# The powers of a diagonal state-space mixer, formed with TensorE products and a table of steps

**Profiler page.** How to read it: one execution, slowest core, us unless ns; L and a number is a source line. 1 busy time by engine, 2 the same in 40 slices (tenths; PEclk the granted TensorE clock), 3 DMA queues, 4 the chain that set the end, 5 groups by cost and what they waited for, 6 DMA issues and landing times.

```text
span 348.3 us, 7793 instructions; the slowest of 8 cores (343.4 to 348.3 us)
## 1 busy us (share of the span) xinstructions
PE 279.1 (80%) x2464; PEld 259.4 (74%) x2464; DVE 255.4 (73%) x558; ACT 235.3 (68%) x599; POOL 55.4 (16%) x86
## 2 busy tenths in 40 slices
PE   0104223589899999999999989997999999999794
PEld 0103112578888999989899989997899999998683
DVE  3999979757676666664666567789997767779952
ACT  0999996356678877764665533998879778589200
POOL 2300000070013333310111000103344331000000
PEclk9999999999999999999999999999999999999989
DMA  5990000024549999990578620223799987423102
GB/s 152 255 237 2 0 0 2 5 74 123 171 127 270 253 247 240 249 271 12 161 207 215 203 65 2 61 63 66 146 202 214 233 202 134 102 98 122 60 3 61
DMA packets 18297, 46.23 MB, mean 133 GB/s; under 512 B 2000, under 2 KB 3152, under 8 KB 18256
## 3 DMA queue, kind: packets, MB, share of 16 engines
q0 software_dynamic: 10080, 19.93, 29.0%
q1 hardware_dynamic: 8176, 25.80, 22.8%
HBM read 45.19 MB, written 0.53 MB: 131 GB/s over the span
## 4 chain that ended last, share of the span: by engine, by line
PE 56%; ACT 19%; DVE 14%; issue 8%; DMA 1%; DVEq 1%; ACTq 0%
PE psum L94 36%; PE psum L1169 10%; ACT e_v L1249 5%; ACT m_angle L514 4%; ACT m_z L524 4%; PE psum L1188 3%; DVE e_v L1339 2%; PE psum L565 2%; PE psum L947 1%; DVE e_v L1344 1%; PE psum L602 1%; PE psum L1133 1%; DVE w_low L204 1%; PE psum L595 1%; DVE m_z L320 1%
## 5 line engine op out<-in xcount | busy, mean ns | idle before, releaser
L1249 ACT ACTIVATE e_v<-e_second,e_first 128x128 f32<-128x128 f32 x224 | 68.7, 395 | 0.0
L1339 DVE SCALAR_TENSOR_TENSOR e_v<-e_v,e_tau 128x512 f32<-128x512 f32 x64 | 46.9, 749 | 13.6 <-ACT e_v L1249 13.2
L1169 PE MATMUL psum<-e_w,w_raw 128*128 128x258 f32 x224 | 54.7, 388 | 0.0
L94 PE MATMUL psum<-x_high,w_high 128*128 128x258 f32 x176 | 50.8, 289 | 0.8 <-DVE w_low L204 0.8
L245 POOL DMA_DIRECT2D d_low<-down_rows x32 | 28.0, 876 | 138.6 <-ACT d_low L239 138.6
L94 PE MATMUL psum<-x_low,w_high 128*128 128x258 f32 x176 | 49.8, 283 | 0.0
L94 PE MATMUL psum<-x_high,w_low 128*128 128x258 f32 x176 | 49.8, 283 | 0.0
L204 DVE TENSOR_TENSOR w_low<-w_raw,w_high 128x1024 fp32r<-128x1024 f32 x31 | 37.9, 1225 | 14.1 <-ACT w_high L199 14.1
L1169 PEld LDWEIGHTS psum<-e_w,w_raw 128*128 128x128 f32 x224 | 41.4, 195 | 5.0
L199 ACT CAST w_high<-w_raw 128x1024 fp32r<-128x1024 f32 x31 | 32.5, 1051 | 12.7 <-PE psum L94 8.6
L94 PE MATMUL psum<-x_high,d_high 128*128 128x258 f32 x128 | 39.8, 311 | 0.0
(11 more groups left out here) (234 smaller groups left out, 682.0 us busy)
## 6 DMA issues: line engine op xcount, KB each, us to landing
w_raw<-weights SPq DMA_DIRECT2D x47, 512.0 KB, 5.3
d_high<-down_rows POOLq DMA_DIRECT2D x32, 256.0 KB, 5.7
d_low<-down_rows POOLq DMA_DIRECT2D x32, 256.0 KB, 5.5
w_high<-weights POOLq DMA_DIRECT2D x3, 512.0 KB, 5.5
w_low<-weights POOLq DMA_DIRECT2D x3, 512.0 KB, 13.1
out<-tokens SPq DMA_DIRECT2D x4, 129.0 KB, 3.2
m_inputs<-mix SPq DMA_DIRECT2D x1, 259.0 KB, 2.7
e_keys<-keys SPq DMA_DIRECT2D x2, 128.0 KB, 3.9
```

What stands on the lines that cost most here:

```text
L94: last = pe.matmul(out, w, v, start=start and n == 1, stop=stop and n == 3 * len(terms))
L1169: last = pe.matmul(o, stream.raw(u, part, f), self.WF[:, c % self.WS], start=start, stop=stop)
L1249: made = act.activation(self.V[:, i % self.VS, h, r], self.S2[:, y * KH + h], ACT.Identity, bias=self.S1[:, y * KH + h, rg * self.RG + r:r ...
L1339: dve.scalar_tensor_tensor(a, a, self.TAU[:, y * KH + h:y * KH + h + 1], a, ALU.is_ge, ALU.mult).then_inc(self.kept, 1)
```

**Old kernel.**

| what | value |
|---|---|
| median of 3 runs | 351.23 us (350.12 to 375.06) |
| profiled execution, its own time | 349.93 us |
| its span on the slowest core | 348.3 us |
| TensorE / VectorE / ScalarE busy, whole span | 80% / 73% / 68% |
| TensorE busy, 20 to 50 us | 7.75 of 30 us |
| VectorE busy, 20 to 50 us | 27.26 of 30 us |
| ScalarE busy, 20 to 50 us | 29.95 of 30 us |

**Task.**

```python
def _L0_tok_ref(C, log_dt, log_w_real, w_imag, L):   # 256 channels, 64 states, L = 512
    dt = jnp.exp(log_dt)
    Cc = C[..., 0] + 1j * C[..., 1]
    w = -jnp.exp(log_w_real) + 1j * w_imag
    dtA = w * dt[:, None]
    K = dtA[:, :, None] * jnp.arange(L)
    Cm = Cc * (jnp.exp(dtA) - 1.0) / w
    K = jnp.einsum('chn,hnl->chl', Cm, jnp.exp(K))
    return 2 * K.real
...
h = h + _L0_attn_ref(_layernorm(h, axis=-1), L0_attn_w_qkv, L0_attn_w_o)
h = h + _L0_ffn_ref(_layernorm(h, axis=-1), L0_ffn_Wq, L0_ffn_keys, L0_ffn_e_down, L0_ffn_e_up)
```

**Change tried.** Turns and log-decays per step are split into two rounded parts, one above the other on the partitions, and multiplied on TensorE by a table that holds 0 to 31 for each of 64 channels. The result stands in PSUM as 16 batches of 1,024 elements, three pairs of banks taking turns. For the turns, three products with one row each add a quarter turn, add a large rounding constant and take it off again, and the negated turns are added last, so that PSUM holds whole turns less turns. ScalarE reads each batch once, for a sine or an exponential. The last of the four doublings writes its products only; pairs of accumulating transposes add them. The negation of the early weights moves from ahead of the mixer's ScalarE work to behind it. The DMA descriptor space of GpSimd is set to 8,192.

```diff
-    TURN_BANKS = (4, 5, 6, 7)
     QUAD = 4
-    DVE_STEPS = 3
-    def __init__(self, core, packed, sb):
-        self.core, self.packed = core, packed
+    HALVES = CHGRP // 2
+    BATCHES = NCH // HALVES
+    PAIRS = 3
+    TURN_BANKS = (6, 7)
+    GROWN = 6
+    LAST = LEVELS - 1
...
-        self.A = sb("m_angle", [P, NCH, SPAN])
-        self.UH = sb("m_uh", [P, 2, BLOCKS, NST, 2])
-        self.M = sb("m_products", [P, 4, 2, BLOCKS // 2, NST])
-        self.K = sb("m_round", [P, CHGRP, SPAN])
+        self.R = sb("m_rotations", [P, NCH, SPAN])
+        self.UH = sb("m_uh", [P, 2, BLOCKS // 2, NST, 2])
+        self.X = sb("m_terms", [P, 2, 2, BLOCKS // 2, NST, 2])
+        self.M = sb("m_products", [P, 4, 2, BLOCKS // 4, NST])
         self.MIX = sb("m_inputs", [P, MIX_W])
+        self.STEPS = sb("m_steps", [P, CHGRP, SPAN], F32R)
+        self.ROWS = sb("m_step_rows", [1, STEP_ROWS * P + 1], F32R)
+        self.TURN = sb("m_turn_parts", [P, 2, 2, 2, P], F32R)
+        self.DECAY = sb("m_decay_parts", [P, 2, 2, P], F32R)
...
+    def pair(self, n):
+        b = 2 * (n % self.PAIRS)
+        return self.core.PS[:, b:b + 2].rearrange("p b n -> p (b n)")
     def gpsimd(self, pool):
         core = self.core
+        pool.dma_start(self.STEPS[:, :, :], self.steps).then_inc(self.steps_in, 16)
+        pool.dma_start(self.ROWS[:, :], self.step_rows).then_inc(self.rows_in, 16)
...
+    def both(self, t, rows):
+        return wide(t[rows].rearrange("p (g n) -> p g n", g=2)[:, :, :, None], [P // 2, 2, NST, 2])
+    def part(self, t, rows, j):
+        return t[rows, :, j].rearrange("p g (n r) -> p g n r", r=2)
+    def highs(self, act, t, source, done):
+        for j in range(2):
+            own = slice(j * CHGRP, (j + 1) * CHGRP)
+            last = act.copy(self.part(t, own, j), self.both(source, own))
+        last.then_inc(done, 1)
+    def lows(self, dve, t, source, highs, done):
+        dve.wait_ge(highs, 1)
+        for j in range(2):
+            own, other = slice(j * CHGRP, (j + 1) * CHGRP), slice((1 - j) * CHGRP, (2 - j) * CHGRP)
+            last = dve.tensor_tensor(self.part(t, other, j), self.both(source, own), self.part(t, own, j).bitcast(F32), ALU.subtract)
+        last.then_inc(done, 1)
     def multiply(self, dve, g):
         z = self.of_group(self.Z, g)
-        dve.wait_ge(self.decays, 1)
-        dve.wait_ge(self.rotations, g + 1)
-        dve.tensor_tensor(z, z, self.of_group(self.A, g), ALU.mult).then_inc(self.powers, 1)
+        dve.wait_ge(self.rotations, 2 * g + 2)
+        dve.wait_ge(self.decays, 2 * g + 2)
+        dve.tensor_tensor(z, z, self.of_group(self.R, g), ALU.mult).then_inc(self.powers, 1)
...
+            if k == self.LAST:
+                dve.tensor_tensor(self.X[:, 0, :, :, :, 0], wr, pr, ALU.mult)
+                dve.tensor_tensor(self.X[:, 1, :, :, :, 0], wi, pi, ALU.mult)
+                dve.tensor_tensor(self.X[:, 0, :, :, :, 1], wi, pr, ALU.mult)
+                dve.tensor_tensor(self.X[:, 1, :, :, :, 1], wr, wide(as_g(Q1)[:, :, None, :], s), ALU.mult).then_inc(self.levels, 1)
+                return
...
-        def angle_steps(steps):
-            dve.wait_ge(self.turned, 1)
-            for b in steps:
-                last = dve.tensor_scalar(self.A[:, :, b], core.PS[:, 1, 0:NCH], float(b), core.QUARTER, ALU.mult, ALU.add)
-            last.then_inc(self.dve_angles, 1)
-        def reduce_turns(g):
-            a, r = self.of_group(self.A, g), self.K[:, :, :].rearrange("p h b -> p (h b)")
-            if g:
-                dve.wait_ge(self.reduced, g)
-            else:
-                dve.wait_ge(self.dve_angles, 1)
-                dve.wait_ge(self.angles, 1)
-            dve.tensor_scalar(r, a, ROUND, None, ALU.add).then_inc(self.rounded, 1)
-            dve.wait_ge(self.rounded, g + 1)
-            dve.scalar_tensor_tensor(a, r, ROUND, a, ALU.subtract, ALU.subtract).then_inc(self.reduced, 1)
-        double(0)
-        angle_steps(range(self.DVE_STEPS))
-        double(1), double(2), double(3)
-        reduce_turns(0), reduce_turns(1)
-        for n in range(4, 8):
-            self.turned_in(dve, dve.tensor_copy, n, self.u_dve)
-        reduce_turns(2), reduce_turns(3)
+        for k in range(LEVELS):
+            double(k)
         for g in range(NGRP):
             self.multiply(dve, g)
         self.place(dve, dve.tensor_copy, 0, range(self.QUAD // 2, self.QUAD), self.mixed_dve)
-    def turned_in(self, eng, copy, n, done):
-        g, a0 = n % 2, 4 * (n // 2)
-        eng.wait_ge(self.u_turned, n + 1)
-        copy(self.U[:, g * P:(g + 1) * P, a0:a0 + 4],
-             self.core.PS[:, self.TURN_BANKS[n % 4]].rearrange("p (a h) -> p h a", a=4)).then_inc(done, 1)
     def place(self, eng, copy, half, channels, done):
...
+        def turn_in(ns):
+            for n in ns:
+                g, a0 = n % 2, 4 * (n // 2)
+                act.wait_ge(self.u_turned, n + 1)
+                act.copy(self.U[:, g * P:(g + 1) * P, a0:a0 + 4],
+                         PS[:, self.TURN_BANKS[n % 2]].rearrange("p (a h) -> p h a", a=4)).then_inc(self.u_in, 1)
+        def rotations(batches):
+            for m in batches:
+                act.wait_ge(self.turns, m + 1)
+                act.activation(self.of_batch(self.R, m), self.pair(m), ACT.Sin, bias=core.QUARTER, scale=-TWO_PI).then_inc(self.rotations, 1)
+        def decays(batches):
+            for m in batches:
+                act.wait_ge(self.exponents, m + 1)
+                act.activation(self.of_batch(self.Z, m), self.pair(self.BATCHES + m), ACT.Exp).then_inc(self.decays, 1)
         act.wait_ge(self.args, 2)
-        act.copy(self.DUP[:, 2:4], as_g(self.DR[:, :]))
+        self.highs(act, self.DECAY, self.DR, self.decay_highs)
         act.activation(self.TH[:, :], self.DR[:, :], ACT.Tanh, scale=0.5)
         act.activation(self.E0[:, :], self.DR[:, :], ACT.Exp).then_inc(self.exps, 1)
         act.wait_ge(self.args, 3)
-        act.copy(self.DUP[:, 0:2], as_g(self.ANG[:, self.ONE])).then_inc(self.dup, 1)
+        self.highs(act, self.TURN[:, 0], self.ANG[:, self.ONE], self.turn_highs)
         for k in range(LEVELS):
             act.activation(self.ER[:, k], self.DR[:, :], ACT.Exp, scale=float(SPAN << k))
+        act.wait_ge(self.turn_lows, 1)
+        act.activation(self.TURN[:, 1], self.TURN[:, 0].bitcast(F32), ACT.Copy, scale=-1.0).then_inc(self.turn_negated, 1)
+        act.wait_ge(core.const_loaded, 16)
         act.wait_ge(self.turns_in, 1)
         first = slice(0, self.POW)
         act.activation(self.SN[:, first], self.ANG[:, first], ACT.Sin, scale=TWO_PI).then_inc(self.sins, 1)
-        act.wait_ge(self.turned, 1)
-        def angles(steps):
-            for b in steps:
-                last = act.activation(self.A[:, :, b], PS[:, 0, 0:NCH], ACT.Identity, bias=core.QUARTER, scale=float(b))
-            return last
-        angles(range(self.DVE_STEPS, self.DVE_STEPS + 2))
         act.wait_ge(self.turns_in, 2)
         act.activation(self.SN[:, self.POW:], self.ANG[:, self.POW:], ACT.Sin, scale=TWO_PI).then_inc(self.sins, 1)
-        angles(range(self.DVE_STEPS + 2, SPAN)).then_inc(self.angles, 1)
-        def decay(steps):
-            for b in steps:
-                last = act.activation(self.Z[:, :, b], PS[:, 0, NCH:2 * NCH], ACT.Exp, scale=float(b))
-            return last
-        decay(range(0, SPAN // 2))
-        self.turned_in(act, act.copy, 0, self.u_act), self.turned_in(act, act.copy, 1, self.u_act)
-        decay(range(SPAN // 2, 3 * SPAN // 4))
-        self.turned_in(act, act.copy, 2, self.u_act), self.turned_in(act, act.copy, 3, self.u_act)
-        decay(range(3 * SPAN // 4, SPAN)).then_inc(self.decays, 1)
-        for g in range(NGRP):
-            a = self.of_group(self.A, g)
-            act.wait_ge(self.reduced, g + 1)
-            act.activation(a, a, ACT.Sin, scale=-TWO_PI).then_inc(self.rotations, 1)
+        rotations(range(6))
+        turn_in((0, 1))
+        rotations((6, 7))
+        decays((0, 1))
+        turn_in((2, 3))
+        decays((2, 3, 4))
+        turn_in((4, 5))
+        decays((5,))
+        turn_in((6, 7))
+        decays((6, 7))
+        for u in range(stream.WHOLE, stream.READY):
+            stream.early_negative(act, u)
         self.place(act, act.copy, 0, range(self.QUAD // 2), self.mixed_act)
     def tensor(self, pe):
         core = self.core
         PS = core.PS
+        const = lambda n: self.ROWS[:, n * P:(n + 1) * P]
+        ones = wide(self.ROWS[:, STEP_ROWS * P:], [1, BANK])
+        def wait_pair(n):
+            before = n - self.PAIRS
+            if before >= self.BATCHES:
+                pe.wait_ge(self.decays, before - self.BATCHES + 1)
+            elif before >= 0:
+                pe.wait_ge(self.rotations, before + 1)
+        def products(n, batch, weights):
+            bank, c = 2 * (n % self.PAIRS), self.HALVES * (batch % 2)
+            for x in range(2):
```

(148 more changed lines are left out.)

**Forecast.** TensorE was to pace the mixer: turns 18.8, exponents 3.8 and transposes 11.7 sum to 34.3 us; from about 14.5, with some 2 us of waits, through at 51. Saving 7 from 351.2 gives 344.2; predicted 344.0, between 339.5 and 349.5.

**After the run.** New time over old: 1.0481, so slower.

The changed kernel takes 368.3 us (median of 4 runs, 368.05 to 368.55) where the kernel before takes 351.8 beside it: ratio 1.0481, 95% interval 1.0456 to 1.0507. Slower, by 16.9 us.

A forecast was written before the change was run, and what follows sets the result against it.

The forecast's parts named there:

- the price of the 80 TensorE products: Mixer turns on TensorE: 80 rounded products of 512 columns at 0.235 us each, 18.8 us in all.
- the grow products: End of the mixer: 512 matmul records, paced by their own issue, running from 51 to 63.3 us instead of ending at 70.2.
- whether the weights would arrive in time: Early weights' low parts: due only at 87 us and, negated near 55, still arrive.
- the transposes: Mixer transposes on TensorE: 0.243 us each, 48 instead of 32 with the added last doubling, 11.7 us.
- TensorE became the pace: Mixer: TensorE work replaces ScalarE's step-by-step filling and sets the pace, first product about 14.5 us, through at 51.
- ScalarE fitted beneath it: Mixer: ScalarE's wide functions, copies and table loads take some 25 us with waits, from 20 on, ending near 52.
- everything from the norm on moved as one block: After the mixer: norm, attention and experts, paced by their own TensorE work, move up whole; 7 us go.
- a rival: Wide mixer products don't overlap: 0.56 us each, 96 take 54 us instead of 23, kernel near 375; over 2% slower: 0.07.

**Why the prediction was wrong.**

**What failed.** 344.0 us were forecast, with a range up to 349.5; 368.3 were measured. The step that failed is the price of the 80 TensorE products that form the turns (the angles, in whole turns, of the mixer). The forecast read 0.12 us from one start to the next for products of 258 columns with 128 rows, in the dense attention work, scaled it by columns to 0.235 us for 512 (the scaling gives 0.238, which changes the sum by 0.2 us), and gave the 80 products 18.8 us, as if the number of rows made no difference. They took 43.6 us, eight batches of 5.45. The excess of 24.8 us is larger than the whole loss of 16.9. Transposes that the forecast had priced too high gave 4.6 us of it back, and the products behind the turns, called grow, added 5.1 on the slowest core.

**The main cause.** 48 of the 80 products have one row of weights, where the others have 128 (the quarter turn, the rounding constant added and taken off). They cost in two ways. Each change between one-row and 128-row products takes 0.295 us beyond the products, 4 in a batch, 9.4 us in all; with the one-row products put together, two changes a batch, the batch took 4.85 us and the kernel 364.5. And while these batches run, the array is at 1.2 GHz: 0.427 us for 512 columns instead of 0.22. Against the forecast's 0.235 that is 80 x 0.192 = 15.4 us, and the two together are the 24.8. With nothing altered but the constant products, their constants spread over 128 rows, the batch took 2.23 us and the kernel 346.1 us, 22 us less than the changed kernel and 1.3% less than the kernel before (ratio 0.9869, interval 0.9843 to 0.9896). With 127 of the rows zero it took 345.2 (one run), so it isn't the data. Whether the rows of the weights or of the other operand matter, and how many are enough, was not tried.

**Why the clock was low.** TensorE's records show no idle time from 15 to 67 us, and still the pace of a product stayed at 0.427 us until about 64 us, when exponents and transposes had replaced the one-row batches. A kernel that kept TensorE busy with dense 128-row products from 3 to 15 us was at the higher level when the batches began, 3.06 us for its first batch, and in its second batch the granted clock fell to 0.50, with TensorE busy throughout, and stayed there for 40 us. On two cores of the changed kernel it rose behind eight transposes at 50 us, and the one-row batches lost it again at 54. The runs show that one-row batches do not bring or hold the higher clock, and that the same batches with 128 rows do; why the chip does so, they don't show. The Trainium skill, in "TensorE: Matmul & The Clock Gate", section "Wait — 56ns, not 53.3ns?", gives back-to-back products of 512 columns as 426.7 ns at the lower and 215.7 at the higher level; the traces agree (0.427 and 0.22 us).

**The second step that failed: the grow products.** These are the small products, one per channel, that make the mixer's outputs. The forecast let them move as they were, 12.3 us long. They took 17.4 on the slowest core (16.3 against 12.2 on the mean of the cores). The change moved ScalarE's negation of three early weights behind the mixer, and with it the 1.5 MB of DMA that waits for it, into the time of the grow products, and TensorE idled 2.31, 5.27 and 3.63 us between them, waiting for no other engine. With the negation put back into an early gap of ScalarE, and nothing else altered, the idle times were 2.04, 2.53 and 1.42 us, grow took 12.2 us and the kernel 365.3. The later idle times come after every 128 product records with their 128 weight loads. Each idle time ends with an instruction fetch: in each, one packet of 16,384 bytes of the instruction queue arrives, and the products go on 1.1 to 1.6 us later. With the transfers in flight the packet of the longest idle time started 2.9 us after the products had stopped, without them 0.3 us. The Trainium skill, in "Runtime: NRT & Kernel Launch", section "Instruction fetch mechanics", says that the sequencer fetches instructions through a DMA queue of its own, in blocks of 16 KiB or 256 instructions, and that crossing from one to the next is mostly hidden. The size and the spacing agree; hidden it is not for products this small, least of all beside other transfers. The forecast had asked whether the weights would arrive in time, and not what their transfer would disturb.

**Mis-sized without harm: the transposes.** The forecast took 0.243 us for one 128 x 128 transpose from the trace before, and 11.7 us for all. In the changed kernel 16 transposes took 0.21 us each, at the lower clock, and the 32 after the clock had risen took 0.11 to 0.12 (16 in 1.76 and 16 in 1.94 us), 7.1 us in all. The sparse mixer of the kernel before had run its transposes at the lower level, 0.213 us from one start to the next, though its windows say 1.00.

**What held.** TensorE became the pace, ScalarE fitted beneath it (over 4 us idle before each sine of the changed kernel but the first), and everything from the norm on moved as one block: the attention's first product came 19.5 us later and the end 18.2 on the slowest core, 17.0 and 17.5 on the mean of the cores. With the rows filled, the grow products began at 48.9 us, where 51 had been forecast, and the kernel took 346.1, inside the forecast's range. That nearness is partly luck: the turns took 21 us instead of 18.8 and grow 17.0 instead of 12.3, against transposes of 5.5 instead of 11.7. The forecast had named a rival, that wide products take 0.56 us each and the kernel 375, and gave any slowdown of over 2% a chance of 0.07. The measured 5.45 / 10 = 0.545 us a product came near it by luck: the rival charged the recorded durations one after the other, while records of products with 128 rows overlap here as they do in the attention (0.43 to 0.47 us for two with the rows filled).

**What to carry to other kernels.**

A product's price is not its column count alone: read the pace from products with the same number of rows, in the same kind of neighbourhood, and don't mix one-row and 128-row products on TensorE. If a constant has to be added in PSUM, give both operands all 128 rows (zeros will do), at no cost in columns; here the constants grew from 1.5 to 197 KB to load. Compare two traces by the mean of their cores as well as by the slowest, which may be the one with the worst of the idle times. And when a step is moved off the critical path, look at which transfers it releases, and what small, instruction-hungry work runs then.

**What the runs showed of the hardware.**

- A fully busy TensorE can sit at 1.2 GHz: in the kernel with dense products ahead of the mixer the granted clock was 0.50 from 20 us to nearly 60, with 100% busy time. With the rows filled the pace of 2.4 GHz came at about 21.5 us, in the second batch.
- The clock column is no evidence ahead of its first recorded change. The changed kernel's windows say 1.00 from 15 to 60 us while products take 0.427 us, and its first recorded change is at 64.9 us; where the windows of the kernel with dense products ahead say 0.50, its batches take the same 5.45 us. The start-to-start time of like products is the check.
- A change between one-row and 128-row products cost 0.295 us at the lower and 0.20 to 0.24 at the higher level.
- In the grow products of the changed kernel, after an idle time of 2.31 us and within the one of 5.27, the granted clock fell to 0.50, from 78.5 to 99 us; the norm's products from 89.6 to 98.7 us took 9.1 us instead of 8.4.
- Grow products of 16 columns outran the instruction fetch: in the kernel before, in the changed kernel and in the one with the negation put back, every idle time of over 1.2 us between them ended 1.1 to 1.6 us after a packet of 16,384 bytes of the instruction queue had arrived.
